# Two loops' TensorE transposes cut from 128x128 into 64x128 tiles, one PSUM bank for each half of the rows

**Profiler page.** How to read it: one execution, slowest core, us unless ns; L and a number is a source line. 1 busy time by engine, 2 the same in 40 slices (tenths; PEclk the granted TensorE clock), 3 DMA queues, 4 the chain that set the end, 5 groups by cost and what they waited for, 6 DMA issues and landing times.

```text
span 2147.9 us, 176094 instructions
## 1 busy us (share of the span) xinstructions
PE 1844.3 (86%) x81894; PEld 1448.9 (67%) x81894; DVE 1009.1 (47%) x1445; ACT 978.7 (46%) x1828; POOL 322.6 (15%) x265
## 2 busy tenths in 40 slices
PE   6899989998999899989998999899976664767685
PEld 5677779996777799977777999677743332222232
DVE  2444435544444345544443545344410006999848
ACT  1455544443455444445554444355567775222232
POOL 6011151000111500011115000111100001343200
PEclk8899999999999999999999999999999997899898
DMA  5444455574888755758886554588864440000000
GB/s 118 108 168 169 170 223 196 202 229 144 301 307 301 279 187 211 222 177 308 309 309 254 203 210 174 198 311 308 310 242 157 170 171 0 0 0 0 0 0 20
DMA packets 92559, 395.61 MB, mean 184 GB/s; under 512 B 29776, under 2 KB 46288, under 8 KB 46544
## 3 DMA queue, kind: packets, MB, share of 16 engines
q1 hardware_dynamic: 74064, 260.43, 36.2%
q10 hardware_dynamic: 18432, 134.23, 15.3%
HBM read 256.21 MB, written 138.41 MB: 184 GB/s over the span
## 4 chain that ended last, share of the span: by engine, by line
PE 71%; DVE 12%; issue 7%; DMA 5%; ACT 3%; POOL 0%; DVEq 0%; SPq 0%; ACTq 0%; POOLq 0%
PE ps_p L120 30%; PE ps_q L120 26%; DVE z_buf L918 5%; PE ps_q L502 4%; PE ps_p L502 4%; PE ps_q L354 4%; DMA z_buf<-xt_scratch 3%; DVE px_buf L915 2%; ACT px_buf L674 1%; ACT g_b L674 1%; PE ps_p L830 1%; DMA px_buf<-xt_scratch 1%; PE ps_p L792 1%; DVE h_t L682 1%; PE ps_q L149 0%
## 5 line engine op out<-in xcount | busy, mean ns | idle before, releaser
L386 DVE COPY z_buf<-ps_q 128x512 f32<-128x512 f32 x384 | 248.6, 688 | 357.2 <-PE ps_q L120 357.2
L120 PE MATMUL ps_q<-tabs,yt 40*32 40x64 f32 x32768 | 357.3, 227 | 32.2 <-issue 10.8
L120 PEld LDWEIGHTS ps_q<-tabs,yt 40*32 40x32 f32 x32768 | 335.9, 105 | 50.7 <-issue 47.3
L343 POOL COPY t_in<-modes 128x400 f32 (+1 forms) x132 | 119.0, 901 | 1305.3 <-PE ps_q L354 755.7
L453 ACT ACTIVATE px_buf<-ps_p 128x512 f32<-128x512 f32 x512 | 264.3, 603 | 94.7 <-PE ps_p L120 94.7
L120 PE MATMUL ps_p<-tabs,z_buf 64*64 64x64 f32 x16384 | 270.3, 220 | 0.0
L120 PEld LDWEIGHTS ps_p<-tabs,z_buf 64*64 64x64 f32 x16384 | 252.7, 135 | 22.2 <-issue 22.2
L363 DVE COPY yt<-ps_q 40x320 f32<-40x320 f32 x264 | 127.5, 483 | 170.5 <-PE ps_q L354 168.7
L363 ACT COPY yt<-ps_q 40x320 f32<-40x320 f32 x264 | 111.3, 421 | 187.8 <-PE ps_q L354 186.2
L386 ACT COPY z_buf<-ps_q 128x512 f32<-128x512 f32 x128 | 74.9, 585 | 184.2 <-PE ps_q L120 184.2
L120 PE MATMUL ps_p<-z_buf,conv_w 32*32 32x512 f32 (+1 forms) x4096 | 153.5, 616 | 5.4 <-DMA z_buf<-xt_scratch 4.2
(11 more groups left out here) (208 smaller groups left out, 2352.7 us busy)
## 6 DMA issues: line engine op xcount, KB each, us to landing
px_buf<-xt_scratch SPq DMA_DIRECT2D x134, 1024.0 KB, 5.1
xt_scratch<-px_buf ACTq DMA_DIRECT2D x128, 1024.0 KB, 4.3
z_buf<-xt_scratch SPq DMA_DIRECT2D x96, 1024.0 KB, 5.1
w_raw<-in_sw SPq DMA_DIRECT2D x16, 400.0 KB, 10.3
px_buf<-in_x SPq DMA_DIRECT2D x4, 768.0 KB, 8.2
z_buf<-xr_scratch SPq DMA_DIRECT2D x128, 24.0 KB
xr_scratch<-z_buf SPq DMA_DIRECT2D x2, 768.0 KB, 8.1
xr_scratch<-g_b SPq DMA_DIRECT2D x2, 768.0 KB, 8.9
```

The costliest lines, as they stand in the source:

```text
L120: return pe.matmul(*a, skip_group_check=True, **k)
L343: nc.gpsimd.tensor_copy(dst, src).then_inc(s["t_in_ready"], 1)
L386: return copy(z_px.rearrange("p (w o) -> p w o", o=CH)[:, :, c:c + 8], SLOT[half][e].rearrange("p (w o) -> p w o", o=8))
```

**Starting point.**

| what | value |
|---|---|
| median of 3 runs | 2146.96 us (2145.41 to 2150.95) |
| profiled execution | 2149.7 us, span 2147.9 us |
| PE busy | 1844.3 us (86%) |
| weight loads (PEld) busy | 1448.9 us (67%) |
| DVE busy | 1009.1 us (47%) |
| ACT busy | 978.7 us (46%) |
| POOL busy | 322.6 us (15%) |
| chain that ended last, PE's share | 71% |

**Computes.**

```python
x_ft = jnp.fft.rfft2(x, norm='ortho')
out = jnp.einsum('bixy,ioxy->boxy', x_ft[:, :, :20, :20], w)      # 20 x 20 modes kept
x1 = jnp.fft.irfft2(out_ft, s=(64, 64), norm='ortho')             # out in a zeroed spectrum
x2 = jnp.einsum('bchw,oc->bohw', x, cw) + cb[None, :, None, None]
x = _gelu(x1 + x2)
```

**Change tried.** Each transpose of the two loops becomes two: one of the upper 64 rows and one of the lower 64, each with a 64-column identity and 128 weight columns, into two different banks. An evicting engine then takes the bank of one row half instead of every second group of columns. The rows of one table and the order of the modes in `yt` follow from it, and a `settle` (a semaphore increment by TensorE) stands ahead of each group of transposes.

```diff
@@ pe_turn_modes
+            settle(pe)
             for k in range(KXI):
-                last = pe.transpose(ps_q[:, 128 * k:128 * k + 128], t_in[:, 128 * k:128 * k + 128], ident)
+                for r in range(2):
+                    rows = slice(64 * r, 64 * r + 64)
+                    last = pe.transpose(SLOT[0][r][:, 64 * k:64 * k + 64], t_in[rows, 128 * k:128 * k + 128],
+                                        ident[rows, rows])
             last.then_inc(s["pe_s3"], 1)
@@ modes_out
-                src = ps_q[64 * b:64 * b + 40, 0:640].rearrange("p (x o) -> p o x", o=CH)
+                src = ps_q[64 * b:64 * b + 40, 0:1024].rearrange("p (r x o) -> p o r x", r=2, o=CH)
                 dst = yt[64 * e:64 * e + 40, 512 * b:512 * b + 512].rearrange("p (o x) -> p o x", x=32)
-                last = copy(dst[:, :, 0:KEPT], src[:, 16 * e:16 * e + 16])
+                last = copy(dst[:, :, 0:KEPT].rearrange("p o (r x) -> p o r x", r=2),
+                            src[:, 16 * e:16 * e + 16, :, 0:KEPT // 2])
@@ pe_turn
+                settle(pe)
                 for e in range(2):
-                    for g in range(4):
-                        c = 512 * (2 * h + e) + 128 * g
-                        last = pe.transpose(SLOT[n % 4][e][:, 128 * g:128 * g + 128], xt_b[p][:, c:c + 128], ident)
+                    for i in range(4):
+                        for r in range(2):
+                            rows = slice(64 * r, 64 * r + 64)
+                            dst = SLOT[n % 4][r][:, 256 * e:256 * e + 256]
+                            if (l + 1) % 2 == 0:
+                                dst = dst[:, 64 * i:64 * i + 64]
+                            else:
+                                dst = dst.rearrange("p (g i c) -> p i g c", g=2, i=4)[:, i]
+                            c = 512 * (2 * h + e) + 128 * i
+                            last = pe.transpose(dst, xt_b[p][rows, c:c + 128], ident[rows, rows])
@@ turn_out(eng, copy, l, q, n, r)  (was e)
-            src = SLOT[n % 4][e].rearrange("p (i g c) -> p c g i", i=4, g=4)
-            dst = xh[p].rearrange("p (c g d i) -> p d c g i" if par == 0 else "p (c d g i) -> p d c g i",
-                                  d=4, g=4, i=4)
-            return copy(dst[:, d], src)
+            if par == 0:
+                src = SLOT[n % 4][r].rearrange("p (d g c) -> p c g d", d=8, g=2)
+                dst = xh[p].rearrange("p (c r g h d) -> p h r c g d", r=2, g=2, h=2, d=8)
+            else:
+                src = SLOT[n % 4][r].rearrange("p (e g c) -> p c e g", e=2, g=8)
+                dst = xh[p].rearrange("p (c h e r g) -> p h r c e g", h=2, e=2, r=2, g=8)
+            return copy(dst[:, h, r], src)
@@ dft_tables
-                    tab[64 * b + 32 * r + 4 * kk + j, 376:440] = m[:, KXI * ((j - 2 * kk) % 4) + kk]
+                    tab[64 * b + 32 * r + 10 * (j // 2) + 2 * kk + j % 2, 376:440] = m[:, KXI * ((j - 2 * kk) % 4) + kk]
```

More of the change, by code:

```diff
@@ L498, in pe_turn, with turn_out @@
                     pe.wait_ge(s[f"xb_load{p}"], 16 * ((QUADS + 1) * l + q + 1))
+                settle(pe)
                 for e in range(2):
-                    for g in range(4):
-                        c = 512 * (2 * h + e) + 128 * g
-                        last = pe.transpose(SLOT[n % 4][e][:, 128 * g:128 * g + 128], xt_b[p][:, c:c + 128], ident)
+                    for i in range(4):
[8 more added lines that the diff above has]
+                            last = pe.transpose(dst, xt_b[p][rows, c:c + 128], ident[rows, rows])
                 last.then_inc(s["pe_e"], 2 if first(q) and n == 3 else 1)
-        def turn_out(eng, copy, l, q, n, e):
-            p, d, par = n // 2, 2 * (n % 2) + e, (l + 1) % 2
+        def turn_out(eng, copy, l, q, n, r):
+            p, h, par = n // 2, n % 2, (l + 1) % 2
             eng.wait_ge(s["pe_e"], pe_step(l, q, n))
-            src = SLOT[n % 4][e].rearrange("p (i g c) -> p c g i", i=4, g=4)
-            dst = xh[p].rearrange("p (c g d i) -> p d c g i" if par == 0 else "p (c d g i) -> p d c g i",
-                                  d=4, g=4, i=4)
-            return copy(dst[:, d], src)
+            if par == 0:
[5 more added lines that the diff above has]
+            return copy(dst[:, h, r], src)
         def pe_forward_w(pe, l, q):
```

**Predicted.** TensorE was taken to bound both loops. Shorter ends of 183 turns at 0.054 us gave 10 us, the settles perhaps taking a little back: 2147 - 9 = 2138 us, range 2045 to 2157.

**After the run.** The kernel now needs 3.5% less time.

The changed kernel takes 2072.48 us (median of 4 runs, 2067.21 to 2079.28) against 2146.96 us. The ratio is 0.9651, 95% interval 0.9605 to 0.9698: 3.5% faster, about 75 us. The profiled execution took 2079.28 us, its span is 2077.3 us.

What follows compares the result with a forecast made beforehand.

Steps and rivals of the forecast that it cites:

- so there the load is the bound, near 1 ns a column: Transposes of both loops: 128-column weight loads set the pace, so two row tiles still need about 110 ns a pair.
- 0.84 ns a column: Moving side of TensorE matmuls: 0.43 us for 512 columns, so 128 moving columns make 107 ns.
- The rival: Both loops: load not the bound, a pair about 60 ns; 1632 + 660 transposes save 115 us, about 2032 us; one in five.
- The slower case: Both loops: 336 added settles each open a 0.17 us gap, 57 us against the 10, about 2195 us; slower 0.17.
- may give a little back: Added settle instructions in both loops: a small loss against the 10 us gain; estimate 2147 - 9 us.
- The end of each turn: Last matmul before the hand-over moves 64 columns, 54 ns less; over 183 turns of both loops 10 us.

**Why the prediction was wrong in its mechanism, though the time fell within its range.**

**Main cause.** The time fell from 2146.96 to 2072.48 us because the transposes themselves became cheaper, which the prediction's sum had put at nothing. The old transposes were paced by their 128 moving columns: TensorE started one every 109 ns, 0.85 ns a column, and it did so just as well when each loaded only 96 weight columns instead of 128 (2146.93 us, ratio 0.9986, from 0.9972 to 1.0001; still 109 ns). The change halves the moving columns and lets two row tiles work at once. One row tile alone starts a record about every 62 ns; the two side by side together start one every 32 ns, so a pair takes 64 ns where a transpose took 109. Thirty-two transposes for four images at 45 ns less are 1.44 us, and the back loop's period fell from 10.20 to 8.78 us. With the back loop changed alone the kernel took 2075.11 us, with both loops 2072.48.

That the time fell within the range (2045 to 2157 us) is luck: the sum behind it came to 2138, and its only gain, 10 us, doesn't carry the range down to the measured 2072.48.

**The failed step: "so there the load is the bound, near 1 ns a column".** From it the prediction took that a pair of row tiles, with 128 loaded columns each as before, would still need about 110 ns. It was argued from 64x64 tiles, whose records take the same 15.3 ns, or 61 ns a set of four, whether 40 or 64 columns move (58 ns from start to start; the 61 count in the length of the last record). That showed that the moving columns don't set the pace there, but not that the load's columns do. A row tile that loads 128 columns and moves 64, alone, takes about 62 ns, with twice the load of the 64x64 tile. So these 58 to 62 ns belong to something that 40 to 64 moving and 64 to 128 loaded columns change little or not at all. What it is stays open. The 111 ns of a 128-column load were no price of its own either: each transpose brings one load, and the load kept step with the matmul. The sum gave 9 us; the whole gain is about 75.

The Trainium skill, "TensorE: Matmul & The Clock Gate", section "LDWEIGHTS (loading the stationary operand)", gives a load of P columns P / 1.2 ns, 107 ns for 128. The traces don't bear that out as a pace here: where the upper and the lower tiles are issued in blocks, loads of 128 columns into one row tile follow each other about every 62 ns. The measurement decides.

**The evidence that was there.** The trace of the kernel before already parted the two sides: its first stage has transposes of 128x96 weight tiles with 128 moving columns, and its tail has sets of four 128x32 weight tiles with 128 moving columns, and of eight 32x64 ones with 512:

```profile
33.94 1.95 PE L149 MATMUL ps_q<-tabs,px_buf 128*96 128x128 f32 x16
...
1764.62 1.12 PE L120 MATMUL ps_p<-px_buf,fc 32*64 32x512 f32 x16 [0.67 <-DVE h_t L682]
1765.50 1.10 PE L120 MATMUL ps_q<-px_buf,fc 32*64 32x512 f32 x16
1768.39 1.95 PE L120 MATMUL ps_p<-g_b,fc 128*32 128x128 f32 x64 [1.80 <-ACT g_b L674]
```

Sixteen transposes with 96 loaded columns and sixteen sets with 32 each take 1.95 us, and in both the starts are 109 ns apart, as with 128. The change also halves the rows of a tile, and no run parted rows from moving columns; but a set with 512 moving columns takes 0.44 us with 32 rows here, and one with 128 rows takes 0.43 us in the same tail, so there the columns set the pace and not the rows. The figure that follows, 0.84 ns a column, was in the prediction and made 107 ns for 128 columns, where 109 were measured; it was set aside for a bound by the load that no row had separated.

**The rival had the mechanism and a size too large.** The case "a pair takes about 60 ns", given one chance in five, put the time at 2032 us, 115 us less; the run gave 75. Per pair it was nearly right (64 ns). The back loops gave 60 us in their steady periods against 1632 x 0.05 = 82, partly because the saving is 45 ns, not 50, and partly because the first quads of each loop don't gain. The front loop was the larger miss: 660 transposes were to give 33 us, but the traces show 11 us in the front loops, and the whole kernel with the modes' transposes left as they were can't be told from the changed one (2075.11 us, ratio 0.9642 from 0.9614 to 0.9671, against 2072.48 us and 0.9651 from 0.9605 to 0.9698). In the first layer the gain arrives, 0.22 us a period, 7 us in all. In the others the convolution then waits for its 1 MB input: 19.4 us of such waits against 4.2 before, and 3.5 with the modes' transposes left as they were. With half of that input loaded these waits are 0.3 us, all four layers run at 6.50 us and the kernel takes 2045.21 us.

**The slower case, settles that open 0.17 us gaps, didn't come.** In the changed trace the first transpose of a quad starts 0.21 us behind the matmul ahead of it instead of 0.16, some 3 us in 51 turns, and in the front loops 0.52 us as before. So the sum was right to expect that the settles "may give a little back".

**The end of each turn, 10 us in the sum,** was named as the only gain, 54 ns a turn. This term was right: from the start of the last transpose to that of the next matmul it is 154 ns instead of 202, which makes 9 us in 183 turns. It is part of a saving many times as large.

**Row tiles work at the same time even when the program doesn't interleave them.** With the upper tiles of each step issued ahead of its lower ones the kernel took 2099.84 us: 41 ns a record in most quads, not 62, since records of one row half start while some of the other half that stand ahead of them are still to come. The Trainium skill, "TensorEngine Tiling (Array Packing)", section "Key Properties", says that tiles operate independently and can load and multiply in parallel. The traces agree: 32 ns a record with the two row tiles interleaved, 62 with one alone.

**What to carry to other kernels.**

To find what paces a stream of loads and matmuls, vary one side at a time: two stages with the same pace and different moving columns don't prove that the load sets it, and a load that keeps step with its matmul isn't a bound. Where a float32 transpose moves 128 columns, cutting it into two row tiles of 64, interleaved and each into its own bank, took 64 ns here in place of 109. Before counting such a gain in every loop, look at which transfer would land last in the shorter period.

**What the runs showed of the hardware that was not expected.**

**The clock was low for longer at the start of the back loops.** There TensorE waits ahead of the first transposes, for the last activations and, in the changed kernel, for the second input tile as well:

```profile
301.68 1.28 PE L515 MATMUL ps_q<-tabs,px_buf 64*128 64x64 f32 x32 [1.87 <-ACT px_buf L458]
304.80 1.97 PE L515 MATMUL ps_p<-tabs,px_buf 64*128 64x64 f32 x32 [1.84 <-DMA px_buf<-xt_scratch]
```

Busy time, granted clock and DMA by window (columns: window, length, PE, PEld, DVE, ACT and POOL busy, granted clock, DMA share, GB/s), the kernel before and then the changed kernel, first layer:

```profile
308.00:313.00 5.00, 3.75 (x37) 3.57 (x38) 2.83 (x5) 2.60 (x6) 4.75 (x5) 1.00 0.99 382
313.00:327.00 14.00, 10.11 (x343) 9.76 (x344) 4.57 (x7) 3.89 (x7) 13.38 (x11) 0.88 0.43 152
```

```profile
301.60:307.60 6.00, 3.25 (x64) 2.93 (x64) 2.73 (x5) 2.42 (x5) 5.75 (x5) 0.59 1.01 392
307.60:311.00 3.40, 2.38 (x78) 2.27 (x82) 0.00 (x0) 0.00 (x0) 3.28 (x3) 0.50 0.99 381
311.00:326.00 15.00, 11.63 (x410) 11.14 (x406) 4.57 (x7) 3.88 (x7) 13.54 (x11) 0.71 0.39 146
```

TensorE was busy for 3.25 of 6.0 us where it had been busy for 3.75 of 5.0, and the granted clock fell to 0.50, the 1.2 GHz level, from 303 to 320 us. In the kernel before it stayed at 1.00 through the turn and was at 0.50 only from 319 to 322 us, behind a wait of 3.89 us (the 0.88 of its second row is the mean). That the waiting caused the lower clock is the order of events in the trace; it was not tried apart. From the last copy of modes to the first finished quad the three layers took 35.3, 38.1 and 36.2 us instead of 31.5, 35.4 and 33.9, 9 us more. How much of that belongs to the change is open: single executions of the other kernels took 104.4 us for the three (96 weight columns, the old turns), 107.4 (the back loop changed alone), 102.6 (tiles in another order) and 101.4 (half of the input loaded), against 109.7 here and 100.7 before.

**A pause that is absent from the changed programs.** In the second layer of the kernel before, `pe_inverse_w` took longer than in the first (timeline, first layer and then second):

```profile
205.28 2.72 PE L120 MATMUL ps_q<-tabs,yt 40*32 40x64 f32 x256
```

```profile
646.71 2.89 PE L120 MATMUL ps_q<-tabs,yt 40*32 40x64 f32 x256
```

TensorE paused for 0.16 us after its fourteenth record in each iteration of that layer, 5 us in 32 iterations. The pause is absent from the changed kernel, and from the one with the back loop changed alone, whose `pe_inverse_w` and front loop are as before; with 96 weight columns instead of 128, at the same number of instructions as before (176094), it is there again. The third layer's back loop loses a further 0.15 us a quad in these two kernels (10.36 us before, against 10.21 in the first two layers), some 2 us, and not in the others. So some 7 us of the 75 seem to come with the shape of the program and not with the pace of the transposes. What the pause is was not settled.
